# Attention by groups of four heads, with the scores in the four 64x64 quarters of the array

**Profile.** The page is one execution under the profiler, slowest core; times in us unless marked ns, Lnnn a source line. Parts: engine busy times, 40 slices in busy tenths (PEclk is TensorE's granted clock), DMA queues, the critical chain, the costliest instruction groups (busy, mean ns, idle before and its releaser), DMA issues.

```text
span 1568.5 us, 33983 instructions
## 1 busy us (share of the span) xinstructions
PE 1499.7 (96%) x11652; PEld 1365.1 (87%) x11652; DVE 1174.0 (75%) x2767; ACT 532.0 (34%) x1710; POOL 400.3 (26%) x362
## 2 busy tenths in 40 slices
PE   2699999999999999999799999999999999999996
PEld 1588888888888888898699999999999999999994
DVE  4567777777777777776888887888878888778875
ACT  3266666665666666655610011100111000110000
POOL 0344444445444444444300000000000000000001
PEclk8899999999999999999899999999999999999998
DMA  6634444444343444323510000000000000000000
GB/s 203 146 92 102 99 103 113 106 110 113 85 107 95 102 100 111 89 63 78 156 48 1 8 7 7 7 2 5 7 7 7 7 0 7 7 7 7 0 8 14
DMA packets 90172, 91.52 MB, mean 58 GB/s; under 512 B 12939, under 2 KB 85263, under 8 KB 90127
## 3 DMA queue, kind: packets, MB, share of 16 engines
q1 hardware_dynamic: 76303, 74.15, 19.4%
q10 hardware_dynamic: 12544, 12.58, 2.7%
q0 software_dynamic: 1280, 4.20, 0.8%
HBM read 40.51 MB, written 8.43 MB: 31 GB/s over the span
## 4 chain that ended last, share of the span: by engine, by line
PE 80%; DVE 6%; ACT 4%; issue 4%; DMA 3%; POOL 2%; SPq 2%; DVEq 0%; POOLq 0%; ACTq 0%
PE bank L1527 34%; PE bank L1143 12%; PE bank L1572 11%; PE bank L1186 5%; PE bank L1228 4%; PE bank L1213 3%; PE bank L1197 3%; ACT prob L798 3%; PE bank L1126 2%; POOL prob L712 1%; DVE masked L963 1%; SPq L613 1%; PE bank L1560 1%; PE bank L1545 1%; DMA stack<-padded 1%
## 5 line engine op out<-in xcount | busy, mean ns | idle before, releaser
L1527 PE MATMUL bank<-me,mx_hi 128*128 128x384 f32 x2048 | 532.5, 341 | 1.3 <-DVE part L1405 1.1
L1527 PEld LDWEIGHTS bank<-me,mx_hi 128*128 128x128 f32 x2048 | 369.7, 188 | 22.9 <-DVE part L1405 1.9
L1410 DVE SCALAR_TENSOR_TENSOR part<-bank,share,part 128x384 f32<-128x384 f32 x448 | 276.1, 617 | 110.8 <-PE bank L1527 97.4
L1527 PE MATMUL bank<-me,mx_lo 128*128 128x384 f32 x1024 | 344.8, 337 | 0.0
L707 POOL TENSOR_TENSOR rotated<-own_part,other_part 128x512 f32<-128x512 f32 x128 | 163.7, 1279 | 356.5 <-DVE other_part L956 356.3
L798 ACT ACTIVATE prob<-masked,neg_max 128x128 f32<-128x128 f32 x512 | 198.4, 390 | 41.4 <-DVE neg_max L969 40.3
L1453 DVE SCALAR_TENSOR_TENSOR out_part<-bank,share_n,out_part 128x256 f32<-128x256 f32 x448 | 193.8, 478 | 16.4 <-PE bank L1572 12.1
L1527 PEld LDWEIGHTS bank<-me,mx_lo 128*128 128x128 f32 x1024 | 192.4, 188 | 0.0
L1330 POOL TENSOR_TENSOR work<-out_part 128x512 f32<-128x512 f32 x16 | 20.5, 1283 | 592.3 <-DVE out_part L1453 592.3
L1143 PE MATMUL bank<-x_hi,w_hi 128*128 128x256 f32 x512 | 158.9, 310 | 4.8 <-DVE x_lo L946 2.8
L712 POOL TENSOR_TENSOR prob<-prob,inv_total 128x512 f32<-128x512 f32 x128 | 148.0, 1156 | 29.7 <-DVE inv_total L975 25.6
(11 more groups left out here) (143 smaller groups left out, 2842.0 us busy)
## 6 DMA issues: line engine op xcount, KB each, us to landing
qk<-rotated SPq DMA_DIRECT2D x512, 64.0 KB, 2.1
stack<-padded SPq DMA_DIRECT2D x48, 288.0 KB
x_in<-in_x ACTq DMA_DIRECT2D x16, 768.0 KB, 5.5
v_cross<-v SPq DMA_DIRECT2D x128, 64.0 KB, 2.0
padded<-gray SPq DMA_DIRECT2D x16, 258.0 KB, 2.7
out<-work POOLq DMA_DIRECT2D x16, 256.0 KB, 2.6
work<-in_w_moe SPq DMA_DIRECT2D x9, 384.0 KB, 4.0
qk<-in_w_qkv SPq DMA_DIRECT2D x8, 384.0 KB, 4.9
```

Source lines behind the costliest of these rows:

```text
L1410: nc.vector.scalar_tensor_tensor(out=(qkv if e == EXPERTS - 1 else part)[:, t, :], in0=src, scalar=by, in1=part[:, t, :], op0=ALU.mult, op ...
L1527: last = nc.tensor.matmul(dst, s[:, ct, t * P:(t + 1) * P], w[:, e, ct, :], start=(n == 0), stop=(n == 3 * CT - 1))
```

**Old kernel.**

| | us |
|---|---|
| median of 3 runs | 1571.95 (1571.64 to 1573.35) |
| profiled execution | 1570.2 |
| its span | 1568.5 |

**Computes.**

```python
gray  = einsum('bchw,c->bhw', x, w)                    # 16 images, 256x256
edge  = sqrt(square(conv(gray, scharr))).sum(1) / 2    # two 3x3 filters
h = edge
# attention on layernorm(h): 16 heads of 64, window 64, 256 tokens an image
xn = rms_norm(layernorm(h)); q, k, v = split(xn @ w_qkv.T)
q, k = rope(q), rope(k)
attn = where((qpos >= kpos) & (qpos - kpos <= 64), q @ k.T / 8, NEG)
h = h + softmax(attn) @ v @ w_out.T
h = h + mixture_of_experts(layernorm(h))               # 16 experts, not touched
```

**Patch.**

- The scores are computed for a group of two pairs (four heads) in one go. Head 0 of both pairs goes to one bank, head 1 to the other, and a block's parity picks the partitions, so that four neighbouring products use four different 64x64 quarters of the array. From then on the index `p` of mask, exponential and transposition means one head of both pairs, no longer one pair.
- The scores of group g+1 are computed during group g, so two units of 512 columns ahead. `masked`, `prob` and `prob_t` keep two buffers each.
- The transposed probabilities get a bank of their own (one, for both units of a group); the product with the values, the split of its result and the output projection go by groups, the product one group later than before.
- The edge filters are computed as eight products of 32 columns an image, each filter in a bank, instead of four of 64 columns, and ScalarE reads them by two instructions of 128 partitions instead of eight of 32.
- Ahead of the loop: transfers of the first images move to GpSimd's queue, the query table of the rotation is scaled on the chip, and chunks of weights are loaded earlier.

```diff
         # scalar engine
-                positive(act, o_done, PAIRS * n + p - 1)
+                positive(act, o_done, GROUPS * n + p // 2)
...
             def body(n, edges, load):
-                for p in range(PAIRS):
...
-                        transposed(n, p)
-                        exponent(n, p + 1, range(BLOCKS))
...
+                for g in range(GROUPS):
+                    if g:
+                        split_o(n, g - 1)
+                        values(n + 1, g - 1)
...
+                    exponent(n, 2 * g + 2)
+                    transposed(n, 2 * g)
+                    exponent(n, 2 * g + 3)
+                    if edges and g == GROUPS - 1:
+                        split_x(n + 2)
+                    transposed(n, 2 * g + 1)
+                    if edges and g == 0:
+                        edge_size(n + 2, (0, 1))
         # exponent(n, p), as before:
                 act.wait_ge(max_done, PAIRS * n + p + 1)
                 positive(act, t_done, PAIRS * n + p - 1)
         # tensor engine
+            def convolve(f):
...
+                for which in range(2):
+                    for strip in range(STRIPS):
+                        last = nc.tensor.matmul(bank[which][STRIP * strip:STRIP * (strip + 1), :], band[:, which, :],
+                                                stack[:, :, strip, :], start=True, stop=True)
...
+            def scores_ready(n, g):
+                pe.wait_ge(moved[g % GROUPS], 16 * MOVES * (n + g // GROUPS + 1))
+                last_image = isinstance(n, int) and n == IMAGES - 1
+                positive(pe, masked_done, PAIRS * n + 2 * (g - 1 if last_image else g))
+            def scores(n, g):
+                for t in range(TT):
+                    for pair in range(2):
+                        for part in range(2):
+                            b = 2 * t + part
+                            for head in range(2):
+                                rows = slice(HEAD_DIM * head, HEAD_DIM * (head + 1))
...
+                                to = (TT * pair + t) * KEYS
+                                last = nc.tensor.matmul(
+                                    scores_banks(n, g)[head][WINDOW * part:WINDOW * (part + 1), to:to + KEYS],
+                                    qk[rows, at, 0, WINDOW * b:WINDOW * (b + 1)], keys, start=True, stop=True)
             def transpose_p(n, p):
                 pe.wait_ge(norm_done, PAIRS * n + p + 1)
+                positive(pe, pt_evac, PAIRS * n + p)
...
             def attend(n, g):
...
+                pe.wait_ge(pt_evac, PAIRS * n + 2 * g + 2)
...
             def body(n, edges, load):
+                for g in range(GROUPS):
...
+                    scores_ready(n, g + 1)
+                    if g:
+                        attend(n, g - 1)
+                    elif not first:
+                        attend(n - 1, GROUPS - 1)
+                    scores(n, g + 1)
+                    project_qk(n + 1, g, 0)
+                    project_qk(n + 1, g, 1)
+                    transpose_p(n, 2 * g)
+                    for t in range(TT):
+                        project_v(n + 1, g, t)
+                    if edges and g == 0:
+                        convolve(n + 2)
+                    if edges and g == GROUPS - 1:
+                        transpose_x(n + 2)
+                    transpose_p(n, 2 * g + 1)
+                    if g:
+                        project_out(n, g - 1)
+                    elif not first:
+                        project_out(n - 1, GROUPS - 1)
```

More of the change, by code:

```diff
@@ L42 @@
 RAW_SLOTS = 5
+FIRST = 3
 MOVES = 8
@@ L581, in bodies_a, with stored_gray, loaded_stack, store_gray @@
             last_body(IMAGES - 1)
-        def store_gray(eng, f):
+        def stored_gray(f):
+            if isinstance(f, int) and f < FIRST:
+                return first_stored, 16 * (f + 1)
+            return gray_stored, 16 * (f - FIRST + 1)
+        def loaded_stack(f):
+            if isinstance(f, int) and f < FIRST:
+                return first_loaded, 16 * TAPS * (f + 1)
+            return stack_loaded, 16 * TAPS * (f - FIRST + 1)
+        def store_gray(eng, f, stored_sem):
+            if not isinstance(f, int):
+                for count in (f + 1, f, loaded_stack(f - 1)[1], stored_gray(f)[1]):
+                    eng.compute_val(count)
             eng.wait_ge(gray_done, f + 1)
-            positive(eng, stack_loaded, 16 * TAPS * f)
+            if not (isinstance(f, int) and f == 0):
+                eng.wait_ge(*loaded_stack(f - 1))
             eng.dma_start(padded[1:ROWS + 1, :].rearrange("(t p) c -> p t c", p=P), gray[:, :, :])\
[L588 to L595, removed]
+                .then_inc(stored_sem, 16)
+        def load_stack(eng, f, loaded_sem):
+            eng.wait_ge(*stored_gray(f))
+            positive(eng, conv_done, f)
             for dx in range(TAPS):
@@ L635, in _ @@
             sp.dma_start(ident[:, :], identity).then_inc(ident_loaded, 16)
[L636 to L643, removed]
-                load_chunk(n)
[L645 to L652, removed]
+            load_chunk(2)
+            sp.wait_ge(*loaded_stack(0))
+            load_chunk(3)
+            sp.dma_start(rope_t[:, 1, :, :], rope).then_inc(rope_loaded, 16)
+            load_chunk(4)
+            sp.dma_start(mask_t[:, :, :], mask).then_inc(mask_loaded, 16)
+            for n in range(RAW_SLOTS, CHUNKS):
+                load_chunk(n)
             sp.wait_ge(w_hi_ready, CHUNKS)
@@ L761, in gray_red, with edge_size @@
                 act.wait_ge(x_loaded, 16 * (f + 1))
-                positive(act, gray_stored, 16 * f)
+                if not (isinstance(f, int) and f == 0):
+                    act.wait_ge(*stored_gray(f - 1))
                 nc.scalar.activation(gray[:, :, 1:COLS + 1], x_in[:, 0, :, :], ACT.Copy,
                                      scale=GRAY[0]).then_inc(gray_first, 1)
[L766 to L779, removed]
+            def edge_size(f, filters):
+                act.wait_ge(conv_done, f + 1)
+                positive(act, h_done, f)
+                for which in filters:
+                    nc.scalar.activation(abs_e[:, which, :, :], bank[which][:, :].rearrange("p (t c) -> p t c", t=TT),
+                                         ACT.Abs).then_inc(abs_done, 1)
             def split_x(f):
@@ L788, in values, with exponent @@
                 act.wait_ge(v_done, GROUPS * m + g + 1)
-                positive(act, o_done, PAIRS * (m - 1) + 2 * g + 2)
+                positive(act, o_done, GROUPS * (m - 1) + g + 1)
                 nc.scalar.activation(v[:, g, :, :], v_bank[:, :].rearrange("p (t c) -> p t c", t=TT),
                                      ACT.Copy).then_inc(v_evac, 1)
[L793 to L797, removed]
+            def exponent(n, p):
+                act.wait_ge(max_done, PAIRS * n + p + 1)
+                positive(act, t_done, PAIRS * n + p - 1)
+                for b in range(BLOCKS):
                     last = nc.scalar.activation(prob[:, p % 2, b, :], masked[:, p % 2, b, :], ACT.Exp,
@@ L817, in _ @@
             gray_red(0)
-            load_image(1)
             for n in range(CHUNKS):
@@ L823, in _ @@
                 nc.scalar.activation(hi, slot, ACT.Copy).then_inc(w_hi_ready, 1)
-                if n == 1:
-                    edge_size(0, 0, 0)
-                    edge_size(0, 0, 1)
+                if n == 2:
+                    act.wait_ge(*loaded_stack(0))
+                    load_image(1)
+                    edge_size(0, (0,))
                     gray_red(1)
-                if n == 4:
                     split_x(0)
+                    load_image(2)
+                if n == 3:
+                    act.wait_ge(rope_loaded, 16)
+                    nc.scalar.activation(rope_t[:, 0, :, :], rope_t[:, 1, :, :], ACT.Copy,
+                                         scale=float(HEAD_DIM) ** -0.5).then_inc(rope_scaled, 1)
                 if n == 7:
-                    load_image(2)
-            values(0, 0)
-            gray_red(2)
+                    values(0, 0)
+                    edge_size(1, (0, 1))
+                    gray_red(2)
             values(0, 1)
-            for half in range(2):
-                edge_size(1, half, 0)
-                edge_size(1, half, 1)
             values(0, 2)
@@ L840, in _ @@
             values(0, 3)
-            exponent(0, 0, range(BLOCKS))
+            exponent(0, 0)
+            exponent(0, 1)
             def last_body(n):
-                transposed(n, 0)
                 for p in range(PAIRS):
-                    if p < PAIRS - 1:
-                        exponent(n, p + 1, range(BLOCKS))
-                    if p:
-                        transposed(n, p)
+                    if p == 0:
+                        split_o(n - 1, GROUPS - 1)
+                        values(n, GROUPS - 1)
+                    transposed(n, p)
+                    if p < PAIRS - 2:
+                        exponent(n, p + 2)
                     if p == 2:
```

(170 more changed lines are left out.)

271 lines of the change are left out of this document (131 added, 140 removed).

**Forecast.** The prediction took a closed loop of ScalarE and TensorE, 11.3 us a group, as the bound: 45.8 us an image against 43.8 gives +34 us, start and last image may return 5, so 1602 us, range 1555 to 1655.

**After the run.** Change in run time: +3.7%.

| | before | after |
|---|---|---|
| median (us) | 1572.31 (1571.64 to 1573.35, 4 runs) | 1630.28 (1628.26 to 1634.15, 4 runs) |
| span of the profiled execution | 1568.5 | 1630.0 |
| ratio | | 1.0371 (95%: 1.0349 to 1.0393) |

The kernel is 3.7% slower. In what follows a unit is one head of both pairs (512 columns), and a group is two units; an image has four groups. Here are TensorE's transpositions, scores, products with the values and edge filters after the change in the stretch 150 to 550 us (the transposition row answers to the earlier trace rows): count, busy time and mean of one, then the idle time before them and what ended it.

A forecast was written before the change was run, and what follows sets the result against it.

The forecast's parts named there:

- The size of the loop: Image loop, TensorE and ScalarE: two units of 3.0 us plus 5.3 us of TensorE alone close at 11.3 us a group.
- The saving that could not be collected: TensorE's scores: four products side by side, a group's scores 1.1 us instead of 2.1, TensorE work 9.1 instead of 10.2.
- The step that was too small: Image border: four groups and 0.6 us for the split before the last copy make 45.8 us an image against 43.8.
- the sum: Whole kernel: 13 bodies at +2.0 us and two without filters give +34 us; start and last image may return 5.
- the start and the last image: Outside the steady image loop: better overlapped after the change, they may return 5 us.
- The clock: TensorE in the image loop: waits of about 1 us may also lower the clock; no size given.
- The strongest other way: ScalarE's chain is shorter and hides behind TensorE, score saving kept, about 1500 us; faster was given 0.2.

**Why the prediction was right.**

**The cause.** The kernel became slower (1630.3 us from 1572.3, ratio 1.037) because ScalarE's exponentials came to lie in a closed loop with TensorE. A unit is one head of two pairs, a group is two units. After the change the exponential of unit p+2 has to wait until unit p is transposed, since there are two buffers of probabilities, and it stands in ScalarE's program ahead of the copy of unit p's transposed probabilities, which TensorE needs next. The prediction said this and it is shown: with ScalarE's order alone changed, the copy in front of the exponential, the kernel took 1535.4 us; with four buffers and ScalarE's order kept it took 1513.4. Either one alone opens the loop and turns the slowdown of 58 us into a gain of 37 or 59. The single bank that both units' transposed probabilities pass through is part of the loop too; no run changed it.

**The size of the loop.** The forecast was 11.3 us a group: two units of 3.0 us (transposition, four exponentials, copy, handovers) and 5.3 us in which TensorE alone does the products with the values, the scores and two projections. Measured were 2.97, 3.00 and 5.05 us, together 11.02. All the terms were durations of the old trace read in a new order: the four exponentials took 1.55 us instead of 1.64, from a transposition's start to the exponential's 0.70 instead of 0.63. Nearly all of the difference lies in TensorE's part: 1.05 us instead of 1.2 for the products with the values, 1.04 to the projections' start instead of 1.1 for the scores, 2.96 instead of 3.06 for the projections.

**The saving that could not be collected.** The prediction took a group's scores to fall from 2.1 to about 1.1 us: they take 1.10. TensorE's own work in a group was taken as 9.1 us and is 8.84 where the loop is open. That four quarters are the reason is shown too: the same number of products kept to two diagonal quarters of the array took 1.96 us, in one bank or in two, and the kernel 1678.9. The Trainium skill, "TensorEngine Tiling (Array Packing)", section Tiling Modes, has four independent tiles in the 64x64 mode; 1.10 against 1.96 us agrees with it. Its section Performance Considerations warns that the copies out of PSUM may become the bottleneck after a fourfold speedup of TensorE; the one here is 1.8-fold. This trace does not show that in the sense of a full engine: ScalarE fell from 63.30 to 47.88 us busy in 100 while it set the pace.

**The step that was too small.** The prediction gave 1602 us, 28 less than measured, within its range of 1555 to 1655. The term that was mis-sized is the border between two images: four groups and 0.6 us for the split of x were to make 45.8 us an image. An image takes 47.2 us, or near 48.8 when the clock falls for a moment: four times 11.02 and 3.1 us for the border, whose two groups take 12.96 and 12.3 us. That the sum is only 1.4 us short is in part luck, since the loop was taken 0.28 us a group too long. In the first border group the filter products and their absolute values stand in the same queues, and TensorE, which may not write the next scores before those have been read, waits 2.04 us for them; the prediction took the filters to hide in the waits. In the other the wait of 0.95 us for the copies is replaced by one of 2.17 us for the split x.

In spans the kernel grew by 61.5 us where the sum had 29 (34 for the loop, less 5). Of the 32 us between them 19 lie in the second to the fifteenth loop body. Six lie in the first, which takes 54.3 us instead of 46.2: TensorE waits there 2.64 us for a transfer and 3.24 for the edges' absolute values, with the granted clock down to 0.50 behind both. That these waits make the difference is read from the timeline, not tested. Six more lie in the start and the last image, which were to return 5: the loop starts at the same time (75.3 and 75.7 us) and the last image's attention takes 1.6 us more. The experts have the last one. The sum also counted thirteen bodies with filters and two without; the loop has fourteen and one, which makes its 34 us 32.

**The clock.** The prediction named waits of about 1 us as a possible cost. Behind the waits of 0.95 us within the steady groups none is seen: the stretches of 10 us from 290 to 330 us show a granted clock of 1.00. The granted clock over the whole span went from 0.983 to 0.976. The stretch 330 to 340 us shows one fall, right behind the wait of 2.04 us at the border, from full speed to half of it, 0.83 on average; the group's scores there took 1.76 us instead of 1.10, and such images are 1.5 us longer. There are four of them in the loop, so about 6 of the 58 us. Opening the loop does not by itself end the falls: with the copy in front of the exponential TensorE waited 1.9 to 2.6 us for the split x at the border, and the clock fell behind five of these waits. With four buffers, where the longest wait is 1.2 us and TensorE is 95 to 97% busy, the loop's windows show 1.00.

**The strongest other way** was that ScalarE's chain is short enough to hide behind TensorE, for about 1500 us. For the change as made it did not hold: the exponentials take 30.5% of the chain of waits. About its time is what the kernel takes once four buffers free the exponential from TensorE (1513.4 us).

**What to carry to other kernels.**

When a pipeline is made one step deeper, count the buffers with it: an instruction that writes p+2 into two buffers waits for the last reader of p, and everything behind it in its engine's queue waits too. Write the order of every engine as one list and look for a loop that goes through an instruction put ahead of what its own release depends on; the loop's length is the sum of durations that the old trace already has, and an engine that is half idle can set it. If such a loop is found, try either the order or the depth before the faster arithmetic is judged: here the same change gains 2.5% with the order altered, gains 3.8% with four buffers, and costs 3.7% with neither.

**What the runs showed of the hardware.**

- Score products of 64x64 by 128 columns in fp32: 16 of them (32 records) take 1.96 us in two diagonal quarters, whether neighbours share a bank or not, 1.59 us when they go through two quarters and then through the other two (8 records under way in 0.2 us at first, 16 at the passage), and 1.10 us when neighbours use all four.
- Eight filter products of 32 columns (512 wide) take 1.92 us, four of 64 columns took 2 x 1.08 us before.
- The granted clock fell to half for moments in four images of the changed kernel's loop, each time within about 1 us behind the wait of 2.0 us at the border; in the other images the same wait was followed by no fall. The longest wait of TensorE in the loop's steady part was 2.3 us, and it was busy for over 80 us in 100. One fall, in stretches of 10 us:

```profile
320.00:330.00 10.00, 9.78 (x120) 1.00 0.68 169
330.00:340.00 10.00, 7.96 (x93) 0.83 0.27 66
340.00:350.00 10.00, 8.09 (x105) 1.00 0.16 39
```
